# A small attention's scores from 32 rows of a head, in place of block-diagonal keys filled by DMAs

## The chip, the cores and the metric

One core of one Trainium2 chip runs the whole kernel. The metric is the device time of one execution in microseconds (us), as the median of three runs. The engines are PE (TensorE, matmuls), DVE (VectorE), ACT (ScalarE), POOL (GpSimd) and SP (SyncE, which here only issues DMAs).

## The reference, cut to what matters

```python
x = x + _L0_conv_ref(_gn(x), ...)      # group norm; attention in 8x8 windows, 16 heads of 32
t = _to_tokens(x)                      # 16 images of 256 tokens, 128 channels
t = t + _L1_attn_ref(_ln_t(t), ...)    # attention over 256 tokens, 8 heads of 16
t = t + _L1_ffn_ref(_ln_t(t), ...)     # 8 experts, the best 2 for each token

def _L1_attn_ref(x, w_qkv, b_qkv, w_out, b_out):     # B, N, C, H, DH = 16, 256, 128, 8, 16
    qkv = (x @ w_qkv + b_qkv).reshape(b, n, 3, H, DH)
    q, k, v = [jnp.transpose(qkv[:, :, i], (0, 2, 1, 3)) for i in range(3)]
    attn = jax.nn.softmax(jnp.einsum('bhqd,bhkd->bhqk', q, k) * c ** -0.5, axis=-1)
    out = jnp.einsum('bhqk,bhkd->bhqd', attn, v)
    return jnp.transpose(out, (0, 2, 1, 3)).reshape(b, n, c) @ w_out + b_out
```

The change is in `attn`'s first einsum, the scores of the second attention.

## The kernel before

The two attentions are one pipeline over 16 images, and the experts follow. An iteration `i` of the pipeline works on eight images at once, each in another stage (`LAGS`, L344): X normalises image i+2, G makes the first attention's queries, keys and values of image i+1, A is the first attention of image i, M (image i-1) makes the first residual sum, its layer norm and the second attention's queries, keys and values, Bm (image i-2) is the second attention, R (i-3) its output and the second layer norm, L and K (i-4, i-5) route the tokens to experts and write them to the tensor `slots` with indirect DMAs (L573, POOL). Each engine has its own program, written out by hand: in every iteration it walks through eight steps n = 0 to 7 (a head of Bm in each), and what it does in a step, and in which order, is fixed. Engines meet through semaphores alone, so an engine that waits holds up all that stands behind it in its own program. The image number j counts from 0 below. In the first five and last five iterations some stages have no image.

A product in full precision is made of rounded parts: a value is split into a high part in type fp32r and a low part, the rest. For the second attention, M makes the keys at n = 5 and 6 (PE L1254 into the bank pM; ACT L637 writes the high part of `kst1`, DVE L928 the low part), and the queries at n = 6 and 7 (ACT L666 writes `q1`, DVE L902 puts the low part over the rows 64 and up). The columns of the weight matrix are laid out twice on the host, so that a group g of four heads has its 64 rows in rows 0 to 63 and again in 64 to 127: rows 0 to 63 of `q1` keep the high part, rows 64 to 127 the low.

A head has 16 rows. To take one head's scores out of products over all 128 rows, its keys stand in a tile that is zero in every other head's rows: `kbd1[par]`, one for each parity of the image, 128 x 4096 elements, set to zero once (POOL L506) and filled by SP with eight DMAs for each image (L434), one for each block of 16 rows. SP issues them when the low part is done (`m_klo`), and PE waits for all eight (L1173, `k1_dma`) before the first head of the next iteration. A head then takes four matmuls (L1179): two halves of 128 queries by two parts of the keys, each over 128 rows and 256 columns, into pSB for even n and pSA for odd n.

What stands around them in PE's program: at n = 0 and 4 the first attention's scores follow (L1198, 64 matmuls of 32 rows and 64 columns for pSA and pTA); at n = 0 the projections, the transposes of an earlier head (L1210, after POOL's L539), and the transposes of the first attention's fourth unit (L1295, after POOL's L547) come ahead of head 1. DVE takes a head's row maxima (L937), ACT the exponentials (L695), DVE the reciprocals (L829), POOL the scaling (L539). In step 6 POOL issues four indirect DMAs of K's image (L573) between two of its scalings.

At the start, SP issues the loads of the constants, and ACT waits for all of one group (`d_c1`, L719) before it scales and rounds the second attention's weights (L721, L723); DVE makes their low part (L1016) and finishes the group norm's statistics, and only then comes to image 0's first attention (L952).

## Time and profile before

| | us |
|---|---|
| median of 3 runs (786.25 to 789.47) | 787.8 |
| the profiled execution's own time | 789.49 |
| its span, from the first to the last instruction | 786.7 |
| busy: PE / DVE / ACT / POOL | 617.4 / 542.1 / 507.0 / 472.6 |
| attentions, about | 0 to 625 |
| experts and output, about | 625 to 787 |

Busy time is what an engine spent in its own instructions; the waits for semaphores are the rest. In a timeline each row has a start and a length in us, the engine, the source line, the operation with its output and input tile and their shape, and how many instructions were merged in it (x4: four). The bracket at the end gives how long the engine was idle just before, and who ended that idle time; "issue" is idle time that ended with nothing that the profile shows, as for a DMA whose landing it could not match. A matmul's length holds its way through the array, so two that follow each other overlap. PEclk is the granted TensorE clock as a part of full speed: 1.00 is 2.4 GHz and 0.50 is 1.2 GHz; a value between is a stretch with both.

### The profile page before, as it was taken

The page shows a single profiled execution, that of the slowest core. Times are in us where ns is not written, and L with a number is a line of the kernel's source. Part 1 is how long each engine was busy: PE and PEld are TensorE (multiplying, and loading weights), DVE is VectorE, ACT ScalarE, POOL GpSimd, SP SyncE. Part 2 cuts the span into 40 slices and gives each one's busy share as a digit, 9 for nine tenths or more (in the row PEclk, how much of TensorE's full clock was granted, in tenths as well). Part 3 has the DMA queues.
Part 4 walks back from the last instruction along what each step waited for, and adds up shares of the span by engine and source line. Part 5 has one row for each costly group of instructions (what it writes and reads, how often), then busy time and mean ns, then how long its engine had stood idle before and what let it go on. Part 6 is the DMA issues. An engine that isn't in the chain of part 4 may idle for free. (4 is left out here: it accounts for less than half of the span.)

```text
span 786.7 us, 19818 instructions
## 1 busy us (share of the span) xinstructions
PE 617.4 (78%) x6838; PEld 522.7 (66%) x6838; DVE 542.1 (69%) x1593; ACT 507.0 (64%) x1427; POOL 472.6 (60%) x524
## 2 busy tenths in 40 slices
PE   3677988888888898898988888887665099999910
PEld 2566877777767777687777767766544088888810
DVE  5666667889888897878889888894443255656622
ACT  3455878877787776877877787765551066666600
POOL 6354646565776856667585775755643426666645
PEclk9698999999999999999999999999885599999975
DMA  7002113031330413214041230412552123333248
GB/s 217 10 2 35 17 20 83 22 90 24 88 78 35 108 20 91 54 58 109 9 104 25 87 83 36 102 26 79 163 173 83 48 56 90 88 90 85 78 128 220
DMA packets 54217, 59.25 MB, mean 75 GB/s; under 512 B 10370, under 2 KB 49410, under 8 KB 53602
## 3 DMA queue, kind: packets, MB, share of 16 engines
q1 hardware_dynamic: 44918, 45.65, 23.1%
q0 software_dynamic: 4544, 9.38, 3.5%
q10 hardware_dynamic: 4656, 2.95, 1.3%
q8 instruction: 55, 0.90, 0.5%
q14 instruction: 44, 0.36, 0.1%
HBM read 36.00 MB, written 28.64 MB: 82 GB/s over the span
## 5 line engine op out<-in xcount | busy, mean ns | idle before, releaser
L539 POOL TENSOR_TENSOR pb<-pb,rcb 128x512 f32<-128x512 f32 x128 | 152.3, 1190 | 166.1 <-DVE rcb L829 165.5
L584 POOL DMA_INDIRECT ysl<-yo,dst x78 | 74.8, 959 | 59.4 <-DVE yo L1111 43.5
L695 ACT ACTIVATE pb<-pSB,mxb 128x256 f32<-128x256 f32 x128 | 59.6, 470 | 52.6 <-DVE mxb L937 51.8
L1210 PE MATMUL pTB<-ident,pb 128*128 128x128 f32 x512 | 83.0, 287 | 12.3 <-ACT ptb L709 8.8
L547 POOL TENSOR_TENSOR pa<-pa,rca 128x512 f32<-128x512 f32 x64 | 67.3, 1051 | 29.7 <-DVE rca L1002 29.7
L709 ACT ACTIVATE ptb<-pTB 128x512 f32<-128x512 f32 x128 | 77.1, 602 | 4.8 <-PE pTB L1210 4.8
L695 ACT ACTIVATE pb<-pSA,mxb 128x256 f32<-128x256 f32 x128 | 59.8, 476 | 30.0 <-DVE mxb L937 29.8
L573 POOL DMA_INDIRECT slots<-rec,slot x64 | 63.2, 988 | 17.5 <-issue 17.1
L1210 PEld LDWEIGHTS pTB<-ident,pb 128*128 128x128 f32 x512 | 60.4, 146 | 16.7 <-issue 10.9
L715 ACT ACTIVATE pta<-pTA 128x512 f32<-128x512 f32 x64 | 38.5, 602 | 45.0 <-PE pTA L1295 44.7
L937 DVE TENSOR_REDUCE mxb<-pSB 128x2 f32<-128x512 f32 x64 | 43.8, 685 | 25.9 <-PE pSB L1179 25.6
L1179 PE MATMUL pSB<-kbd,q 128*128 128x256 f32 x256 | 46.7, 306 | 18.5 <-issue 16.6
L1295 PE MATMUL pTA<-ident,pa 128*128 128x128 f32 x256 | 42.8, 294 | 18.1 <-POOL pa L547 15.0
L1085 DVE COPY xs<-pG 128x256 f32<-128x256 f32 x39 | 16.6, 425 | 55.7 <-PE pG L1364 55.7
L1179 PEld LDWEIGHTS pSB<-kbd,q 128*128 128x128 f32 x256 | 36.7, 196 | 26.9 <-issue 24.5
L1270 PE MATMUL pOA<-pta,v 128*64 128x64 f32 x1024 | 45.8, 234 | 7.2 <-ACT t2f L677 5.6
L992 DVE TENSOR_REDUCE sma<-pa 128x8 f32<-128x512 f32 x64 | 43.6, 682 | 11.0 <-ACT pa L685 10.1
L980 DVE TENSOR_TENSOR pa<-pa,mxa 128x512 f32<-128x512 f32 x64 | 51.0, 796 | 0.3
L1138 PE MATMUL pG<-xnh,w0h 128*128 128x256 f32 x120 | 41.7, 348 | 10.9 <-ACT v L654 5.7
L1270 PEld LDWEIGHTS pOA<-pta,v 128*64 128x64 f32 x1024 | 37.2, 143 | 18.6 <-issue 14.6
L1179 PE MATMUL pSA<-kbd,q 128*128 128x256 f32 x256 | 49.0, 316 | 0.0
L937 DVE TENSOR_REDUCE mxb<-pSA 128x2 f32<-128x512 f32 x64 | 43.8, 684 | 6.9 <-PE pSA L1179 5.8
(214 smaller groups left out, 1953.2 us busy)
## 6 DMA issues: line engine op xcount, KB each, us to landing
slots<-sel_dram SPq DMA_DIRECT2D x16, 1040.0 KB
kbd<-kst SPq DMA_DIRECT2D x128, 64.0 KB
xt<-slots SPq DMA_DIRECT2D x39, 130.0 KB, 2.2
xch<-x_ch_dram SPq DMA_DIRECT2D x4, 512.0 KB, 6.2
xt<-x_tok_dram SPq DMA_DIRECT2D x16, 128.0 KB, 2.8
xch<-t SPq DMA_DIRECT2D x16, 128.0 KB, 2.0
fw<-f_dram SPq DMA_DIRECT2D x1, 2048.0 KB, 9.3
yc<-ysl SPq DMA_DIRECT2D x8, 256.0 KB, 9.2
```

The source lines that it names most:

```text
L539: pool.tensor_tensor(pb[:, b, :, :], pb[:, b, :, :], rcb[:, b, :].unsqueeze(2).to_broadcast([128, 2, TOK]), ALU.mult).then_inc(sb_nrm, 1)
L547: pool.tensor_tensor(pa[:, u, :, :], pa[:, u, :, :], rca[:, b, :].unsqueeze(2).to_broadcast([128, 8, WIN]), ALU.mult).then_inc(sa_nrm, 1)
L573: pool.indirect_dma_start(slots, bass.IndirectOffsetOnAxis(ap=slot[:, K.par, k, s:s + 1], axis=0), rec[:, K.par, s, k, :], None).then_inc( ...
L584: pool.indirect_dma_start(ysl, bass.IndirectOffsetOnAxis(ap=dst[:, t % YB, n:n + 1], axis=0), yo[:, t % YB, n, :], None).then_inc(y_dma[t ...
L695: last = a.activation(pb[:, b, qc, :], (pSB, pSA)[n % 2][:, qc * TOK:(qc + 1) * TOK], ACT.Exp, bias=mxb[:, b, qc:qc + 1], accum_out=smb[:, ...
L709: a.activation(ptb[:, (J.j * BU + k) % PTBUFS, :, :], pTB[:, :].rearrange("p (a b) -> p a b", a=2), ACT.Copy).then_inc(tb_ev, 1)
L937: v.tensor_reduce(mxb[:, b1, :], bank[:, :].rearrange("p (a k) -> p a k", a=2), AX.X, ALU.max, negate=True).then_inc(sb_max, 1)
L980: v.tensor_tensor(pa[:, u, :, :], pa[:, u, :, :], mxa[:, b, :].unsqueeze(2).to_broadcast([128, 8, WIN]), ALU.subtract).then_inc(sa_sub, 1)
L992: v.tensor_reduce(sma[:, b, :], pa[:, u, :, :], AX.X, ALU.add).then_inc(sa_sum, 1)
L1179: mm = pe.matmul((pSB, pSA)[n % 2][:, qc * TOK:(qc + 1) * TOK], q1[:, Bm.par, n // 4, qc * 128:(qc + 1) * 128], kbd1[Bm.par][:, part, n // ...
L1210: mm = pe.transpose(pTB[:, kc * TOK + qc * 128:kc * TOK + (qc + 1) * 128], pb[:, k % PBUFS, qc, kc * 128:(kc + 1) * 128], ident[:, :])
L1270: mm = pe.matmul(pOA[WIN * jj:WIN * jj + WIN, w * WIN:(w + 1) * WIN], v0[:, J.par, w, jj, u, :, :].rearrange("p a d -> p (a d)"), pta[:, u ...
```

## The change

The queries and keys of a head are put in 32 neighbouring rows: 16 rows of one copy and 16 of the other. Head 4g + r has rows 32r to 32r + 31. In `q1` the first 16 of them hold the high part and the last 16 the low part; `k1` has the same 16 dimensions in both halves, once as high parts and once as low parts (`part`). A head's scores are then four matmuls over 32 rows, where before they were four over 128, with the same number of columns. The tiles `kst1` and `kbd1` go, with the setting to zero and the eight DMAs for each image, and PE's wait for them; `k1` has a buffer for each parity. The rows are put in order on the chip: four ACT activations and one copy make `w1p` from `w1s`, and the biases are loaded in sixteen DMAs of 16 rows where there were two. [...] ACT writes 0 or the rounded value, and DVE subtracts that from the value in all 128 rows.

```diff
-C0_DMAS, C1_DMAS, F_DMAS = (2 + NCH) * 16, 8 * 16, 16
+C0_DMAS, C1_DMAS, F_DMAS = (2 + NCH) * 16, 22 * 16, 16
...
+        w1p = sa_("w1p", [C, W1COLS])
...
-        kst1 = sa_("kst1", [128, 2, 2, TOK], f32r)
-        kbd1 = [sa_(f"kbd1_{p}", [128, 2, 2, 4, TOK], f32r) for p in range(2)]
+        k1 = sa_("k1", [128, 2, 2, 2, TOK], f32r)
...                                                              # SP, constants
-            sp.dma_start(bq1s[:, :], bq1).then_inc(d_c1, 16)
-            sp.dma_start(bk1s[:, :], bk1).then_inc(d_c1, 16)
+            for r in range(4):
+                for t in range(2):
+                    rows, of_head = slice(PAD1 * r + D1 * t, PAD1 * r + D1 * t + D1), slice(64 * t + D1 * r, 64 * t + D1 * r + D1)
+                    sp.dma_start(bq1s[rows, :], bq1[of_head, :]).then_inc(d_c1, 16)
+                    sp.dma_start(bk1s[rows, :], bk1[of_head, :]).then_inc(d_c1, 16)
...                                                              # SP, an iteration
-                if M is not None:
-                    wait(sp, m_klo, M.j + 1)
-                    if M.j < 2:
-                        sp.wait_ge(z_k1, M.j + 1)
-                    for h in range(8):
-                        rows = slice(D1 * h, D1 * h + D1)
-                        sp.dma_start(kbd1[M.par][rows, :, :, h % 4, :].bitcast(f32), kst1[rows, :, :, :].bitcast(f32))\
-                          .then_inc(k1_dma[M.par], 16)
...                                                              # POOL
-                if X is not None and X.j in (2, 3):
-                    pool.memset(kbd1[X.par][:, :, :, :, :].bitcast(f32), 0.0).then_inc(z_k1, 1)
...                                                              # ACT
-                        wait(a, k1_dma[(M.par + 1) % 2],
-                             (M.half + M.par) * 128 if M.j > 0 else 0)
+                        wait(a, sb_mm, (M.j - 1) * BU)
                         for g in range(2):
-                            last = a.activation(kst1[:, 0, g, :], pM[:, g * TOK:(g + 1) * TOK], ACT.Identity,
+                            last = a.activation(k1[:, M.par, 0, g, :], pM[:, g * TOK:(g + 1) * TOK], ACT.Identity,
                                                 bias=bk1s[:, g:g + 1])
...
                             last = a.activation(q1[:, M.par, g, :], pM[:, g * TOK:(g + 1) * TOK], ACT.Identity,
-                                                bias=bq1x[:, g:g + 1])
+                                                scale=is_low[:, 0:1], bias=bq1l[:, g:g + 1])
...
                     a.wait_ge(d_c1, C1_DMAS)
-                    a.activation(w1s[:, 0:QK1], w1s[:, 0:QK1], ACT.Copy, scale=SCALE1).then_inc(c_w1s, 1)
+                    for k in range(2):
+                        for t in range(2):
+                            a.activation(w1p[:, k * QK1:(k + 1) * QK1].rearrange("p (g r t d) -> p g r t d", g=2, t=2, d=D1)
+                                         [:, :, :, t, :],
+                                         w1s[:, k * QK1:(k + 1) * QK1].rearrange("p (g t r d) -> p g t r d", g=2, t=2, d=D1)
+                                         [:, :, t, :, :], ACT.Copy, scale=(SCALE1, 1.0)[k])
+                    a.activation(w1p[:, 2 * QK1:], w1s[:, 2 * QK1:], ACT.Copy).then_inc(c_w1s, 1)
                     a.wait_ge(c_w1s, 1)
-                    a.activation(w1h[:, :], w1s, ACT.Copy).then_inc(c_w1h, 1)
+                    a.activation(w1h[:, :], w1p[:, :], ACT.Copy).then_inc(c_w1h, 1)
...                                                              # DVE
-                            last = v.scalar_tensor_tensor(q1[64:, M.par, g, :], pM[64:, g * TOK:(g + 1) * TOK],
-                                                          bq1x[64:, g:g + 1], q1[64:, M.par, g, :].bitcast(f32),
+                            last = v.scalar_tensor_tensor(q1[:, M.par, g, :], pM[:, g * TOK:(g + 1) * TOK],
+                                                          bq1x[:, g:g + 1], q1[:, M.par, g, :].bitcast(f32),
                                                           ALU.add, ALU.subtract)
...
                     group_variance(GN_PARTS[1], 2)
+                    v.wait_ge(d_c0, C0_DMAS)
+                    v.tensor_reduce(is_low[:, :], ident[:, :].rearrange("p (r t d) -> p t r d", t=2, d=D1)[:, 1, :, :],
+                                    AX.XY, ALU.add).then_inc(z_low, 1)
+                    v.wait_ge(z_low, 1)
+                    v.wait_ge(c_bq, 1)
+                    v.tensor_tensor(bq1l[:, :], bq1x[:, :], is_low[:, :].to_broadcast([C, 2]), ALU.mult).then_inc(z_low, 1)
...                                                              # PE
                             pe.wait_ge(m_qlo, Bm.j + 1)
-                            pe.wait_ge(k1_dma[Bm.par], Bm.half * 128 + 128)
...
+                        r, g = PAD1 * (n % 4), n // 4
                         for qc in range(2):
                             for part in range(2):
                                 mm = pe.matmul((pSB, pSA)[n % 2][:, qc * TOK:(qc + 1) * TOK],
-                                               q1[:, Bm.par, n // 4, qc * 128:(qc + 1) * 128],
-                                               kbd1[Bm.par][:, part, n // 4, n % 4, :],
+                                               q1[r:r + PAD1, Bm.par, g, qc * 128:(qc + 1) * 128],
+                                               k1[r:r + PAD1, Bm.par, part, g, :],
                                                start=(part == 0), stop=(part == 1))
```

## Rows read from the trace of the kernel before

**Rows 1.** Waits of all engines: engine, tile, line, what ended them; total us, times, longest
```profile
PE pSB L1179 <- issue: 16.6, 15, 3.0
```
**Rows 2.** Timeline, an image in the steady part, step 6 to head 1
```profile
462.52 3.79 SPq L434 DMA_DIRECT2D kbd<-kst  x6
...
463.60 1.38 POOL L539 TENSOR_TENSOR pb<-pb,rcb 128x512 f32<-128x512 f32 x1 [1.55 <-DVE rcb L829]
...
465.15 1.08 POOL L573 DMA_INDIRECT slots<-rec,slot  x1 [0.17 <-issue]
...
468.37 0.71 PE L1179 MATMUL pSB<-kbd,q 128*128 128x256 f32 x4 [0.61 <-issue]
...
471.06 1.04 POOL L547 TENSOR_TENSOR pa<-pa,rca 128x512 f32<-128x512 f32 x1
...
472.16 0.66 PE L1295 MATMUL pTA<-ident,pa 128*128 128x128 f32 x4 [0.95 <-POOL pa L547]
...
472.57 0.73 PE L1179 MATMUL pSA<-kbd,q 128*128 128x256 f32 x4
...
473.14 0.28 PE L1138 MATMUL pG<-xnh,w0h 128*128 128x256 f32 x1
...
473.51 0.67 DVE L937 TENSOR_REDUCE mxb<-pSA 128x2 f32<-128x512 f32 x1
```
**Rows 3.** Timeline, PE at head 0 of images 6, 7 (with its next row) and 11
```profile
265.70 0.72 PE L1179 MATMUL pSB<-kbd,q 128*128 128x256 f32 x4 [0.58 <-issue]
...
299.72 0.71 PE L1179 MATMUL pSB<-kbd,q 128*128 128x256 f32 x4 [1.65 <-issue]
300.37 0.27 PE L1198 MATMUL pSA<-k,q 32*64 32x64 f32 x2
...
435.56 0.71 PE L1179 MATMUL pSB<-kbd,q 128*128 128x256 f32 x4 [0.77 <-issue]
```
**Rows 4.** Windows: stretch, length, busy us (x instructions) of PE, PEld, DVE, ACT, POOL, PEclk, DMA share, GB/s
```profile
73.00:80.00 7.00, 6.49 (x61) 5.77 (x54) 4.41 (x10) 4.09 (x13) 3.53 (x5) 0.51 0.01 2
...
301.00:305.50 4.50, 4.50 (x57) 4.24 (x50) 4.10 (x6) 2.49 (x7) 4.48 (x8) 0.62 0.47 190
...
564.00:575.00 11.00, 10.10 (x54) 8.27 (x55) 3.20 (x14) 5.37 (x17) 5.74 (x8) 0.53 1.03 318
```
**Rows 5.** Timeline, head 0 of image 2 (no routing stage yet)
```profile
134.69 0.71 PE L1179 MATMUL pSB<-kbd,q 128*128 128x256 f32 x4 [1.60 <-issue]
...
136.16 0.47 ACT L695 ACTIVATE pb<-pSB,mxb 128x256 f32<-128x256 f32 x1 [0.43 <-DVE mxb L937]
```
**Rows 6.** Timeline, head 0 of image 15, the last
```profile
564.19 0.94 PE L1179 MATMUL pSB<-kbd,q 128*128 128x256 f32 x4 [2.98 <-issue]
...
564.78 1.06 POOL L539 TENSOR_TENSOR pb<-pb,rcb 128x512 f32<-128x512 f32 x1
...
567.55 1.08 PE L1210 MATMUL pTB<-ident,pb 128*128 128x128 f32 x4 [0.71 <-ACT ptb L709]
```
**Rows 7.** Timeline of the start
```profile
2.13 6.35 SPq L389 DMA_DIRECT2D posr<-pos_dram  x16
...
16.22 0.43 SPq L406 DMA_DIRECT2D rbs<-rb_dram  x1
...
21.74 0.42 ACT L721 ACTIVATE q<-q 128x256 f32<-128x256 f32 x1 [0.18 <-DMA rbs<-rb_dram]
22.19 0.84 ACT L723 ACTIVATE w1h<-q 128x768 fp32r<-128x768 f32 x1
23.07 1.19 DVE L1016 TENSOR_TENSOR w1l<-q,w1h 128x768 fp32r<-128x768 f32 x1 [0.81 <-ACT w1h L723]
...
24.89 0.69 DVE L952 TENSOR_TENSOR pa<-pSA,bias 128x512 f32<-128x512 f32 x1
```
**Rows 8.** Timeline, the first attention's transposes of image 1, early in the pipeline
```profile
53.44 0.66 PE L1295 MATMUL pTA<-ident,pa 128*128 128x128 f32 x4 [0.73 <-POOL pa L547]
```
**Rows 9.** DMA issues: KB of one, median us from issue to landing
```profile
xch<-t SPq DMA_DIRECT2D x16, 128.0 KB, 2.0
```

## What the change will do to the time

> **What bounds the kernel now.** First the page: no engine is full over the span, so the order of waits sets the time. Then the list of waits: the longest by far is POOL's for DVE's reciprocals, but that is an engine with time to spare; what the change touches is PE's wait before a head's scores, 16.6 us in 15 cases that end with "issue" [rows 1]. These are the starts of head 0 of an image, one for each, and what is due there is the landing of the eight DMAs that fill the block-diagonal keys.
>
> Then the timeline around one such place [rows 2]. SP issues the eight DMAs one after another (six in 3.79 us), until 466.3; PE has nothing to do from 467.8 and starts head 0 at 468.37. But a little later it stops again, for 0.95 us, for POOL's L547. POOL has had no pause since 463.60: a scaling, four indirect DMAs 1.26 us apart, two scalings. Nothing of that chain hangs on head 0 of the new image. Behind it head 1's scores start at 472.57 and end at 473.30, and DVE takes their maxima at 473.51, only 0.21 us later. So in an undisturbed image of the steady part an earlier head 0 brings 0.21 us at most; PE would meet POOL's chain earlier and wait there.
>
> Undisturbed is the word that counts. From head 0 of image 11 to that of image 12 it is 32.8 us (435.56 to 468.37); from image 6 to 11 it is 169.9 us for five images [rows 3], 5.4 us more than at 32.9 each. The landing of image 7's keys was a microsecond late (wait of 1.65 us), and 1.6 us behind it, at the end of the first attention's 32x64 scores, the granted clock fell to the lower level, 1.2 GHz; in the windows view the mean clock from 301 to 305.5 is 0.62 [rows 4]. Between 70 and 580 us there are eight such falls (the first and last stand in [rows 4]), most of them within 3 us of a wait for keys.
>
> **The change part by part.** The sum is made against the profiled execution, span 786.7, own time 789.5; that is 1.7 above the median 787.8, to which I then add the difference.
>
> *Start, +3.8 (3.0 to 5.2).* SP gets 14 DMAs more ahead of the last one that ACT waits for (L406, issued at 16.22). The sixteen loads of 8 rows took 6.35 us of issue, 0.40 each; a 128-row load takes 0.43 with a gap. So 14 cost 5.6 to 6.6, and L406 goes out at 22.3. It landed 5.5 us after its issue while the queues were full of the constants (ACT's wait ended at 21.74 [rows 7]); by 22 these are through and I take 2.0, the median of the 128 KB copies of [rows 9]: 24.3, 2.6 us late. ACT then has four activations of 128 elements and one of 256 where it had one of 256 (0.42). With 0.2 a piece in a row that is 0.7 more. DVE's low part (L1016) waits for it, and DVE adds a reduction and a multiplication to its list, about 0.2 us each with their semaphores (its L804 to L952 are of that size, 0.17). That makes 2.6 + 0.7 + 0.4 = 3.7, with the extra gaps 3.8. DVE is directly in front of image 0's first attention at 24.89, whose softmax passes from engine to engine with all of them waiting, so nothing hides it.
>
> *The zeroing of 2 tiles on POOL, -0.7 (-1.5 to 0).* The first lies in idle time; the second, 3.5 us at 46.5, holds up image 1's first scaling, for which PE waited 0.73 us [rows 8].
>
> *Head 0 of images 0 to 3, -4.3 (-5.9 to -3.0).* Before image 4 POOL has no slot DMAs ahead of this place, and head 0 is late for everyone: PE waited 1.85, 1.38, 1.60 and 1.08 us, 5.9 in all; in [rows 5] is the third. DVE would follow fully, but ACT had only 0.43 us idle there, and about 0.6 more in the next 2.5 us. So I take 1.85 for image 0, where ACT itself idled 1.7 us, and 0.9, 1.0 and 0.6 for the others. What is late next is ACT, with the evictions of the first attention's values ahead of its exponentials.
>
> *The clock, -1 in images 0 and 1 (-2 to 0), -3 in images 4 to 14 (-5.4 to 0).* Falls that follow the wait for keys go; but in each image PE's idle time moves to the wait for POOL, which becomes 1.5 us long, so falls may come there. I take half of the 5.4 us and a little more for the late landing, which can't recur.
>
> *The matmuls, +3 (0 to +6.7).* Their number and columns stay. Rows in use change from 128 to 32. What the trace has of 32-row matmuls is the first attention's: from the last of head 0's four (300.15: 299.72 + 0.71 less one length, 0.28) to the first 32x64 one it is 0.22 us, where a 128-row matmul follows the same four after 0.12 (473.02 to 473.14) [rows 2, 3]. So going into another tiling costs 0.1 us. For coming out no row stands alone; I take 0.06, between nothing and the 0.1 of going in. At n = 0 and 4 the change of tiling is paid already, at n = 5 to 7 PE has pauses; at heads 1 to 3 it runs without one behind POOL's chain. 3 heads x 14 images x 0.16 = 6.7, at worst; I take under half, since DVE's own chain is nearly as long as PE's.
>
> The Trainium skill says in "TensorEngine Tiling (Array Packing)", Tiling Modes, that changing the tiling mode drains the engine, and changing only the tile doesn't. This speaks against the change: by it each of the eight heads is entered and left with a drain, where six of them were not. By that rule the trace agrees, 0.22 against 0.12 us, and the drain is a small one. Without any drain the sum would be 3 us lower, 779.6.
>
> *The last image, -3 (-5.0 to -1.6).* Its wait is the longest, 2.98 us, and here the chain of waits runs through it. Without it head 0 starts at 561.2. But head 7 of the image before waits for POOL, whose four DMAs and scaling end at 565.84, so these transposes (L1210) move from 567.55 to 565.95 only: 1.6 us [rows 6]. From 564 to 575 the clock was at its lower level with PE busy for 10.1 of 11 us [rows 4]; L1210's four took 1.08 us there and about 0.66 at the upper. If the clock stays up, some 3.4 us more; half a chance of that, rounded down. The low parts of the queries (DVE, 64 rows to 128) have the same number of columns and stay as long; SP's freed 5 us per image only make the loads behind them earlier.
>
> Sum: 3.8 - 0.7 - 4.3 - 1 - 3 + 3 - 3 = -5.2. The profiled execution would take 784.3, the median **782.6 us**.
>
> **The rivals.**
> *A, the clock stays up throughout.* For it: the falls stood behind the waits that go. Against it: the idle time doesn't go, it moves. Clock terms at their ends (-2, -5.4, last image -5.0), no cost for the tiling: 3.8 - 0.7 - 4.3 - 2 - 5.4 - 5 = -13.6, 774.
> *B, the wait goes over to POOL and nothing else comes of it.* For it: 0.95 us in [rows 2] at POOL's L547 in images 4 to 6 and 10 to 13. No clock term, last image -1.6: 3.8 - 0.7 - 4.3 + 3 - 1.6 = +0.2, 788.
> *C, slower: the clock falls in nearly each image.* For it: falls came right behind the 32x64 matmuls, in which a small part of the array works, and the change makes eight more groups like that in each image, beside a POOL wait of 1.5 us. Against it: images 4 to 6 and 10 to 12 had as much idle time in two pieces and the 32x64 matmuls between, and kept the upper level. Price: the 2.1 us by which the image that began at 299.72 was longer than 32.8, for some 8 images that had none: +17 on B, 805. It decides from 4 more falls on.
> *D, slower: a head's four weight loads are no longer hidden,* as they all go to the same 32 rows. Before, the four in 128 rows were hidden (0.12 us from one matmul to the next), and so were the 32x64 ones, so I give it little. Price: if a matmul starts only when the one before it has ended, it is 0.28 us from one to the next in place of 0.12 [rows 2], four times for each of 42 heads on PE's chain: +27 on the sum without its tiling term (779.6), 807. It needs 0.2 us a head to turn the sign. The Trainium skill has the rule in "TensorE: Matmul & The Clock Gate", Part 3: loads overlap with running matmuls only in other row groups; but the full-height matmuls of [rows 2] share all row groups too, and at 0.12 us they overlap.
>
> **How the numbers follow.** Forecast 0.40, A 0.15, B 0.25, C 0.13, D 0.07. A change under 0.5%, 3.9 us, can't be told from none here, so faster is below 783.9. The forecast's own range is 778 to 788, and three quarters of it would be faster: 0.30 + A 0.15 + B 0.04 = 0.49. Slower, above 791.7: C and D 0.20, 0.05 from B and the forecast with the tiling cost at its end: 0.25. The same: 0.26. The range, 773 to 798, leaves out C and D, 0.20.
>
> **What would show it.** Start: image 0's L952 at 28.7 instead of 24.89, with ACT's wait at L719 ending near 24.3. Head 0: no wait at L1179, and at L1295 a wait for POOL near 1.5 us in images 4 to 13, with 32.8 us an image there. Tiling: PE's gap from L1179 to the row behind it 0.16 us longer. Clock: the number of falls between 70 and 580 us, fewer than eight; more than eight is C. The last image: L1210 1.6 us or more nearer to head 7. I am wrong if the start's delay is swallowed before image 1, or if the steady images change by more than 0.3 us at the upper clock.

## The result: 847.4 us, slower by 7.3%

The changed kernel takes 847.36 us (median; 842.09 to 852.15), the one before 792.56 us in ten runs (the 787.8 us above were its first three): 1.0725 times as long, 95% interval 1.0674 to 1.0776. The forecast was 782.6 us in a range of 773 to 798, so it missed in sign and by far more than its range. The profiled execution has a span of 845.1 us against 786.7. (Medians here and below are over all runs; ratios leave out runs that were disturbed, so the two need not agree to the last tenth.)

The page shows where. After, the span, and the granted clock in 40 slices, in tenths of 2.4 GHz:

```profile
span 845.1 us, 19705 instructions
...
PEclk9578999998879797969788796977765569999975
```

The kernel before, the same row:

```profile
PEclk9698999999999999999999999999885599999975
```

Before, the clock is up in every slice from 5 to 28. After, from slice 10 on nearly every second slice holds a stretch at the lower level. The windows view gives these stretches for two images (columns as in [rows 4]), and ahead of them image 3, which has none:

```profile
171.00:206.00 35.00, 31.81 (x393) 25.59 (x394) 29.59 (x84) 27.94 (x86) 23.55 (x27) 1.00 0.13 48
206.00:216.00 10.00, 10.00 (x58) 8.07 (x60) 4.34 (x13) 4.97 (x15) 6.28 (x10) 0.50 0.00 0
216.00:243.00 27.00, 25.24 (x334) 20.13 (x326) 22.51 (x66) 20.67 (x64) 15.91 (x17) 0.99 0.17 61
400.00:411.00 11.00, 11.00 (x68) 8.67 (x69) 5.24 (x16) 5.04 (x15) 6.76 (x10) 0.53 0.01 1
411.00:438.00 27.00, 24.43 (x323) 19.66 (x322) 22.56 (x63) 21.24 (x64) 16.34 (x17) 1.00 0.17 62
```

At 0.50 TensorE is busy all the time (10.00 of 10 us) and gets through 58 matmuls, while VectorE idles more than half. At full clock it has short pauses again (busy for 25.24 of 27 us). The pattern is the same in each of images 4 to 13, the last of which has two such falls. Head 0 in the timeline, images 0, 4, 14 and 15, and around images 9 and 10 what lies between head 0 and head 1 (scores are L1181 now, the second attention's transposes L1212, the first's L1297):

```profile
77.47 0.73 PE L1181 MATMUL pSB<-k,q 32*128 32x256 f32 x4
...
200.97 0.73 PE L1181 MATMUL pSB<-k,q 32*128 32x256 f32 x4
...
394.79 0.73 PE L1181 MATMUL pSB<-k,q 32*128 32x256 f32 x4
399.24 0.66 PE L1297 MATMUL pTA<-ident,pa 128*128 128x128 f32 x4 [1.14 <-POOL pa L538]
399.82 0.73 PE L1181 MATMUL pSA<-k,q 32*128 32x256 f32 x4
400.48 0.48 PE L1140 MATMUL pG<-xnh,w0h 128*128 128x256 f32 x1
...
432.90 0.73 PE L1181 MATMUL pSB<-k,q 32*128 32x256 f32 x4
434.71 0.66 PE L1212 MATMUL pTB<-ident,pb 128*128 128x128 f32 x4
437.37 0.66 PE L1297 MATMUL pTA<-ident,pa 128*128 128x128 f32 x4 [1.16 <-POOL pa L538]
...
588.72 0.73 PE L1181 MATMUL pSB<-k,q 32*128 32x256 f32 x4
...
621.64 0.73 PE L1181 MATMUL pSB<-k,q 32*128 32x256 f32 x4
622.97 0.63 PE L1212 MATMUL pTB<-ident,pb 128*128 128x128 f32 x4 [0.59 <-ACT ptb L699]
...
625.10 0.63 PE L1212 MATMUL pTB<-ident,pb 128*128 128x128 f32 x4 [0.84 <-ACT ptb L699]
```

No head 0 has a wait in front any more; the wait for the keys is gone, as the change says. From 394.79 to 432.90 it is 38.1 us, where it was 32.8 ([rows 2, 3], 435.56 to 468.37). The fall comes at 400, just behind the wait of 1.14 us for GpSimd. In these ten images the kernel before has four falls of 3.4 us (in 7, 8, 9 and 13), the changed one eleven of 10.2 or 13.7 us; the mean clock from 70 to 580 us is 0.96 before and 0.88 after. Head 0s of before stood at 71.55, 199.82, 533.61 and 564.19 us, so the 58.4 us of the two spans divide as follows:

| part | before | after | difference |
|---|---|---|---|
| start to head 0 of image 0 | 71.55 | 77.47 | +5.9 |
| images 0 to 3 | 128.3 | 123.5 | -4.8 |
| images 4 to 13 | 333.8 | 387.8 | +54.0 |
| image 14 | 30.6 | 32.9 | +2.3 |
| image 15 and the experts | 222.5 | 223.5 | +1.0 |

### The profile page after: what moved, and what is told of

The parts are those of the page before. It is cut to its first block and busy times, and to the rows that moved or that the text cites. A ratio compares the mean times of both kernels' runs of the same rounds, so it can differ in the third digit from the quotient of the medians.

```text
span 845.1 us, 19705 instructions
## 1 busy us (share of the span) xinstructions
PE 710.2 (84%) x6838; PEld 571.3 (68%) x6838; DVE 532.0 (63%) x1595; ACT 511.8 (61%) x1431; POOL 465.7 (55%) x522
## 5 line engine op out<-in xcount | busy, mean ns | idle before, releaser
L530 POOL TENSOR_TENSOR pb<-pb,rcb 128x512 f32<-128x512 f32 x128 | 151.3, 1182 | 217.4 <-DVE rcb L825 216.8
L1212 PE MATMUL pTB<-ident,pb 128*128 128x128 f32 x512 | 95.5, 317 | 7.0 <-ACT ptb L699 5.7
L538 POOL TENSOR_TENSOR pa<-pa,rca 128x512 f32<-128x512 f32 x64 | 66.7, 1042 | 43.9 <-DVE rca L998 43.9
L1212 PEld LDWEIGHTS pTB<-ident,pb 128*128 128x128 f32 x512 | 65.6, 159 | 18.2 <-issue 11.4
L1297 PE MATMUL pTA<-ident,pa 128*128 128x128 f32 x256 | 43.5, 297 | 20.9 <-POOL pa L538 18.4
L1140 PE MATMUL pG<-xnh,w0h 128*128 128x256 f32 x120 | 50.1, 417 | 12.7 <-ACT v L644 6.1
L1181 PE MATMUL pSB<-k,q 32*128 32x256 f32 x256 | 54.7, 339 | 0.0
L1272 PE MATMUL pOA<-pta,v 128*64 128x64 f32 x1024 | 50.9, 251 | 2.9 <-ACT pta L705 0.7
L1272 PEld LDWEIGHTS pOA<-pta,v 128*64 128x64 f32 x1024 | 41.7, 158 | 16.1 <-issue 12.4
L1181 PE MATMUL pSA<-k,q 32*128 32x256 f32 x256 | 52.2, 327 | 0.0
L1181 PEld LDWEIGHTS pSB<-k,q 32*128 32x128 f32 x256 | 40.1, 216 | 13.0 <-issue 6.6
L1297 PEld LDWEIGHTS pTA<-ident,pa 128*128 128x128 f32 x256 | 31.7, 152 | 25.4 <-POOL pa L538 21.6
L976 DVE TENSOR_TENSOR pa<-pa,mxa 128x512 f32<-128x512 f32 x64 | 48.6, 760 | 0.3
```

The source lines that it names most:

```text
L530: pool.tensor_tensor(pb[:, b, :, :], pb[:, b, :, :], rcb[:, b, :].unsqueeze(2).to_broadcast([128, 2, TOK]), ALU.mult).then_inc(sb_nrm, 1)
L538: pool.tensor_tensor(pa[:, u, :, :], pa[:, u, :, :], rca[:, b, :].unsqueeze(2).to_broadcast([128, 8, WIN]), ALU.mult).then_inc(sa_nrm, 1)
L1181: mm = pe.matmul((pSB, pSA)[n % 2][:, qc * TOK:(qc + 1) * TOK], q1[r:r + PAD1, Bm.par, g, qc * 128:(qc + 1) * 128], k1[r:r + PAD1, Bm.par, ...
L1212: mm = pe.transpose(pTB[:, kc * TOK + qc * 128:kc * TOK + (qc + 1) * 128], pb[:, k % PBUFS, qc, kc * 128:(kc + 1) * 128], ident[:, :])
L1272: mm = pe.matmul(pOA[WIN * jj:WIN * jj + WIN, w * WIN:(w + 1) * WIN], v0[:, J.par, w, jj, u, :, :].rearrange("p a d -> p (a d)"), pta[:, u ...
L1297: mm = pe.transpose(pTA[:, jj * 128:(jj + 1) * 128], pa[:, u, 2 * jj:2 * jj + 2, :].rearrange("p h k -> p (h k)"), ident[:, :])
```

## The experiments

Three explanations stood open. **Rows**: matmuls over 32 of 128 rows keep the clock up less well. **Switches**: each head now takes TensorE from the full array to 32-row tiles and back, and it runs dry at each. **Wait**: the pause that was in two pieces is in one, in front of L1297.

### Taking away one or the other

Full rows in the changed kernel, nothing else:

```
-  q1[r:r + PAD1, Bm.par, g, ...], k1[r:r + PAD1, Bm.par, part, g, :]
+  q1[:,          Bm.par, g, ...], k1[:,          Bm.par, part, g, :]
```

> The kernel after the change (847 us), with one thing put back: the second attention's score matmuls read all 128 rows of q1 and of k1 instead of the 32 of their head. Transfers, waits and the order are those of after. (The scores are then of four heads mixed: this part of the computation is changed.) Theory R, the granted clock falls because matmuls over 32 rows keep less of TensorE's array at work: the half-speed stretches of images 4 to 13 go away but for a few short ones, the period between two images' first heads falls from 38.1 back to 32 to 33.5 us, and the kernel takes 785 us (780 to 795). Theory W, the clock falls because TensorE's idle time has been gathered into one wait of 1.15 us for GpSimd in front of the transposes of head 1: the wait is still there, the periods stay at 38, and the kernel takes 845 us (838 to 852). Theory T, it falls because every switch between the 32-row tiles and the full array lets TensorE run dry: here the switches are gone too, so T expects what R expects, with the next head's transposes following the last score matmul after 0.12 us instead of 0.22.

Measured: 797.75 us, 1.0058 of before (1.0011 to 1.0105). The 50 us are gone, with the wait still in place. But the clock still falls at that wait in each of images 4 to 13, as no theory said. The windows of three of them:

```profile
239.00:243.00 4.00, 2.87 (x14) 2.87 (x15) 2.62 (x6) 2.38 (x7) 4.00 (x7) 0.58 0.00 0
243.00:273.00 30.00, 26.89 (x376) 23.08 (x374) 25.48 (x75) 23.53 (x74) 19.05 (x21) 1.00 0.16 55
307.00:318.00 11.00, 9.84 (x61) 8.73 (x64) 5.68 (x16) 6.05 (x21) 7.75 (x11) 0.54 0.02 8
345.00:349.00 4.00, 3.16 (x15) 3.05 (x15) 2.68 (x5) 2.37 (x6) 4.00 (x7) 0.57 0.00 0
```

Seven of the ten falls are over within 4 us, as at 239 and 345, and three last some 10 us; after the change all ten last 10 to 14. (The profiled execution took 805.46 us, the longest of ten; in others fewer may be long.) The wait brings the fall, then, and with the 32-row scores behind it the clock stays down longer. Their switches go with them here; they are taken apart below.

The 32-row scores, with their switches, in the kernel before, which has its keys' transfers and its waits:

> The kernel before the change (792 us), with one thing of the change in it: its score matmuls read 32 rows, of q1 and of the block-diagonal keys, instead of 128. The transfers of the keys, the wait for them and everything else are those of before. (The scores lack the terms of the rows left out: this part of the computation is changed.) Theory R and theory T: half-speed stretches of 10 us and more in most of the images from 4 on, periods of about 38 us, and 840 us (825 to 850). Theory W: the idle time of TensorE stands as before, in front of head 0 and of head 1, the clock is that of before, and the kernel takes 790 to 797 us: the before, plus 0 to 0.2 us for each of 42 heads for the switches.

Measured: 830.09 us (824.62 to 834.36). So some 37 us come without the change's longer wait, but most of them in few images: four of images 0 to 13 take 38 to 40 us. The windows view of this run in one of them, and TensorE ahead of the fall in the timeline:

```profile
316.00:329.00 13.00, 13.00 (x74) 10.20 (x74) 7.65 (x20) 6.58 (x21) 8.08 (x11) 0.50 0.16 65
```

```profile
314.10 0.71 PE L1180 MATMUL pSB<-kbd,q 32*128 32x256 f32 x4 [1.93 <-issue]
```

Here the pause in front was 1.93 us. No length of it decides alone, though: the image that begins at 424.43 fell with pauses of 0.45 and 0.95 us, and the next, at 464.31, kept the clock with 0.64 and 0.94. That image shows something else. The row of this run, then that of an image without a fall in the kernel before:

```profile
464.31:497.90 33.59, 30.81 (x388) 24.91 (x389) 28.46 (x79) 26.09 (x80) 23.26 (x27) 1.00 0.27 65
```

```profile
435.56:468.37 32.81, 28.77 (x389) 24.58 (x389) 28.59 (x79) 25.82 (x80) 23.11 (x27) 1.00 0.26 66
```

At full clock an image takes 33.6 us with 32-row scores, against 32.8 to 33.0: TensorE is busy for 2.0 us more, and some 0.7 of them lengthen the image.

Then the wait: eight filler matmuls in it, once in an image, and 32 rows everywhere.

```
+  if n == 0 and K is not None:
+      for f in range(8):
+          pe.matmul(pTA[:, 0:256], w0h[:, 0:128], w0h[:, 0:256], start=True, stop=True)
   wait(pe, sa_nrm, J.j * AU + (u + 1))
```

> The kernel after the change, with eight filler matmuls (128 rows, 256 columns, result overwritten by the transposes behind them) put into TensorE's wait of 1.15 us for GpSimd, in front of the transposes of head 1, once in an image; nothing else. At full clock eight take about 0.9 us, so they fit into the wait. Theory W: the clock no longer falls behind that wait, periods back to 32 to 33.5 us, and 785 us (778 to 800). Theories R and T: the rows and the switches of the other 7 heads are unchanged, the stretches stay in most images, 835 to 855 us.

Measured: 799.33 us, 1.0120 of before (1.0081 to 1.0159). Images 5 to 11 keep the full clock:

```profile
235.42:470.63 235.21, 223.76 (x2773) 181.80 (x2772) 195.57 (x554) 183.33 (x554) 162.77 (x182) 1.00 0.14 50
```

Filling the wait helps as much as full rows do. Neither pure theory stands: "rows" expected 835 or more here, "wait" expected 845 in the first run. The ten long falls need both; either alone leaves few of them.

Last, full rows only in heads 0 to 2, around the place of the fall:

> The kernel after the change, with the score matmuls of heads 0 to 2 of each image over all 128 rows and those of heads 3 to 7 over 32 (the scores of heads 0 to 2 are of four heads mixed). The half-speed stretches of images 4 to 13 begin between heads 0 and 1. If rows decide, and those around the fall do: 785 to 800 us, the stretches gone. If rows decide by their sum over an image: a part of it, 800 to 830 us. If the wait alone decides (W): 845 us.

Measured: 796.23 us, 1.0054 of before (1.0011 to 1.0098), as with all heads. So what stands next to the wait decides, and not the sum over an image. (Short falls are left in images 6 to 11; images 4, 5 and 12 have none, and images 5 and 12 take 32.9 us with the wait of 1.15 us in place.)

### Taking the wait away by its cause

GpSimd reaches L538, for which TensorE waits, behind four slot DMAs and behind L530, which nobody needs yet. The edit exchanges the two in step 7.

```
+  if A is not None and n == 7:
+      normalise pa (wait sa_rcp, multiply, sa_nrm)
   if Bm is not None:
       normalise pb (wait sb_rcp, multiply, sb_nrm)
-  if A is not None and n % 2 == 1:
+  if A is not None and n in (1, 3, 5):
       normalise pa
```

> The kernel after the change with two operations of GpSimd exchanged in step 7 of an image: the first attention's last weights (pa) are normalised before the second attention's (pb), not behind them. So pa, for whose normalisation TensorE waits 1.15 us in front of the transposes of head 1, comes 1.05 us earlier; pb is needed only some 3 us later. Nothing is computed otherwise. Joint theory (from the runs so far: the fall needs both the 32-row matmuls and the wait between heads 0 and 1, and taking either away is enough): no half-speed stretches of 10 us in images 4 to 13, periods of 32 to 33.5 us, 790 us (783 to 800). Theory R, the rows alone: the stretches stay, 835 to 850 us. Against the run with eight filler matmuls (799 us) this one is faster by up to 1 us an image if the wait is really gone, and equal to it if another wait comes in its place.

Measured: 800.18 us, 1.0073 of before (1.0038 to 1.0109). Head 0 and the first attention's transposes of this run, the lines moved by three:

```profile
403.19 0.73 PE L1184 MATMUL pSB<-k,q 32*128 32x256 f32 x4
...
406.73 0.63 PE L1300 MATMUL pTA<-ident,pa 128*128 128x128 f32 x4 [0.22 <-POOL pa L530]
```

The windows view from 206 to 500 us:

```profile
206.00:500.00 294.00, 277.02 (x3484) 223.45 (x3483) 252.35 (x709) 234.78 (x706) 206.54 (x231) 1.00 0.14 51
```

The wait of 1.14 is down to 0.22, and images 4 to 11 run at full clock, all but the first with 32.8 us (image 3 had one fall of 10 us, behind a wait of 0.54 us; the combined run below has the same wait there and no fall). Nothing was filled in or removed; two GpSimd operations changed places, and 47 us went. The Trainium skill describes in "TensorE: Matmul & The Clock Gate", Part 1, how a wait for a DMA that recurs in every piece of work throttles TensorE again in each, and advises to restructure the loop so that it stays warm. The waits there are of 3 to 5 us. In that the fall recurs with the wait the trace agrees: a recurring 1.14 us wait and a fall in each image, a 0.22 us wait and none beside it in images 5 to 12. But here it took no more than 1.14 us. How long the clock then stays down is another matter: 32-row scores beside the wait made it 10 to 14 us where full rows mostly had 3.4.

The start by itself: the order of heads is laid out with the inputs, which takes away the 14 transfers and ScalarE's copies.

```
-  a = a.reshape(a.shape[:-1] + (2, 1, 64))
+  a = a.reshape(a.shape[:-1] + (2, 4, 1, 16))
```

> The kernel after the change with the order of heads in w1 and the query and key biases laid out where the kernel's inputs are put together, instead of by 14 more transfers of biases and five more operations of ScalarE at the start; everything in an image is that of after. If the start costs what the trace of after shows (6 us up to image 0's head 0) and nothing of it is given back, 841 us (836 to 846) with the half-speed stretches of images 4 to 13 as in after. If an earlier start is given back because the images then run closer to their waits, 847 us.

Measured: 846.06 us. Of the 6 us at the start 1.3 are seen at the end, within the scatter of the runs.

Both edits together, and the exchange alone in the kernel before:

> Both of the last two edits. If the costs of the change are its start and the falls of the clock, and both are gone: 783 us (776 to 790), faster than before the change. If what is left (the switches between tile sizes, 0.3 us a head) weighs more than the shorter heads 0 of images 0 to 3 and the freed waits: 790 to 800 us.

> The kernel before the change with the exchange on GpSimd alone. Its TensorE waits 0.95 us for the same normalisation at the same place. If that wait was on the path that sets an image's period, it goes and the period falls by 0.6 to 0.95 us in 13 images: 782 us (778 to 787). If head 0's wait for the keys' transfers only takes it up, 792 us. Against the last run this tells what the change itself is worth once its two costs are gone: equal times would say nothing.

Measured: 795.67 us, 1.0052 of before (1.0018 to 1.0086), and 793.34 us, 0.9976 (0.9940 to 1.0013). The other start took 4.5 us off (800.2 to 795.7), but the intervals of the two runs overlap, and one of the two profiled executions had the fall in image 3. With both costs away the change is not faster than the kernel before. In the kernel before the exchange halves the wait, from 0.95 to 0.5 us, which then ends with VectorE, and brings nothing.

### What is left, and switches against rows

The next two runs ask why the 795.7 us don't fall under the kernel before.

```
+  for f in range(3): pe.matmul(pTA[:, 0:128], ident, ident)     # last image, ahead of each head's transposes
   ...
+  for f in range(10): pe.matmul(pTA[:, 0:128], ident, ident)
   ... totals of the routing ...
+  for f in range(24): pe.matmul(pTA[:, 0:128], ident, ident)
```

> The kernel with the exchange on GpSimd and the weights' order laid out ahead (796 us), plus filler matmuls where TensorE waits at the end: three small ones (128x128 by 128 columns) in front of each head's transposes in the last image, 10 ahead of the totals of the routing and 24 behind them, while the first token rows are fetched (waits of 5.5 and 12.6 us). It spent 75 us at the half clock there against 44 us before the change. If that stretch is what keeps it from being faster than before (it stands level with before up to image 15's head 0, 565.7 against 565.6 us): 786 us (781 to 791). If the fillers only get in the way of the heads, 795 to 800 us.

> The kernel before the change with the same filler matmuls at the end. Its experts begin at the half clock too (44 us up to 632.8), so part of the gain is open to it as well: 788 us (784 to 793). The distance to the last run is what the change is worth with all of its costs taken away: 0 to 4 us.

Measured: 795.05 us (782.73 to 808.72), ratio 0.9970 (0.9924 to 1.0016), and 793.57 us, 0.9999 (0.9969 to 1.0029). Inconclusive for the first, whose runs lie 26 us apart; no gain for the second.

> The kernel with the exchange on GpSimd and the weights' order laid out ahead (periods of 32.8 us at full clock), its score matmuls over all 128 rows (scores of four heads mixed). At full clock in both, the difference of the steady periods is what the switches between 32-row tiles and the full array cost. If they cost what the rows of after show (0.3 us a head for five of eight heads): the period falls to 31 to 31.5 us and the kernel takes 775 us (768 to 782). If only what I had forecast (0.16 us a head), 32 us and 785 us. If TensorE does not set the period here: 32.8 us and 790 to 796 us.

Measured: 777.48 us, 0.9806 of before (0.9773 to 0.9838), the fastest of all, but no version to use, since its scores are not the reference's. The windows of the same 33 us and of the last images, first of the run with 32-row scores (795.7 us), then of this one (whose profiled execution, 782.89 us, was the longest of its four):

```profile
395.00:428.00 33.00, 31.15 (x392) 25.13 (x391) 28.39 (x80) 26.41 (x80) 23.47 (x27) 1.00 0.14 52
485.00:509.00 24.00, 22.44 (x217) 17.47 (x219) 17.09 (x44) 15.10 (x45) 15.09 (x17) 0.72 0.19 67
567.00:642.00 75.00, 45.13 (x189) 33.21 (x190) 25.95 (x133) 21.77 (x60) 29.62 (x40) 0.50 0.21 75
```

```profile
395.00:428.00 33.00, 29.05 (x408) 24.81 (x397) 28.62 (x79) 26.28 (x81) 23.43 (x27) 1.00 0.14 50
485.00:501.00 16.00, 13.14 (x188) 10.93 (x190) 13.51 (x34) 12.61 (x37) 12.83 (x16) 1.00 0.17 68
583.00:628.00 45.00, 16.03 (x66) 12.09 (x67) 15.24 (x86) 6.55 (x12) 17.20 (x25) 0.51 0.21 69
```

In the steady part the 32-row scores keep TensorE busy 2.1 us longer (31.15 against 29.05), 0.26 us a head. Yet the period is 32.8 us in both. All of TensorE's extra work is hidden there, unlike in the kernel before with 32-row scores. Of the 12.1 us between the two spans 2.4 come up to image 4, 5.9 in images 12 to 14 and 3.8 behind head 0 of image 15: the 32-row run loses the clock from 485 on and is at 0.50 for 75 us before the experts are under way, the other for 45.

Then 64 rows in the changed kernel, and the switches put back beside full rows:

> The kernel after the change with score matmuls over 64 rows instead of 32 (the scores of two heads mixed); everything else as in after, switches between tile sizes included. If the switches (TensorE running dry at each) keep the clock down: 845 us as in after. If the rows do, by degrees: between the 798 us of 128 rows and 847 us, with fewer or shorter half-speed stretches, 815 to 835 us; if there is a point that 64 rows already pass, 800 us.

Measured: 843.53 us (842.72 to 849.74), like 32 rows, with the same stretches:

```profile
397.00:408.00 11.00, 11.00 (x67) 8.40 (x68) 5.64 (x17) 5.11 (x15) 7.44 (x10) 0.53 0.01 1
408.00:435.00 27.00, 24.40 (x323) 19.80 (x323) 22.18 (x65) 21.27 (x64) 15.74 (x17) 1.00 0.18 62
```

```
+  pe.matmul((pSB, pSA)[n % 2][:, 0:64], q1[r:r + PAD1, ..., 0:128],
+            k1[r:r + PAD1, ..., 0:64], start=True, stop=True)
   for qc in range(2): ... four matmuls over 128 rows ...
```

> The kernel after the change with score matmuls over all 128 rows (scores of four heads mixed; that run took 798 us), and ahead of each head's four one small matmul over 32 rows (64 columns, overwritten by them): so each head has the switch to 32 rows and back, as in after, but four matmuls over all rows. If the switches keep the clock down: stretches of 10 us at the half clock in every image from 4 on and 840 us (830 to 850). If the small number of rows under the score matmuls does: 800 us (795 to 808), the small matmuls adding some 0.1 us a head where nothing hides them.

Measured: 824.13 us (four runs, two at 816 to 818 and two at 830 to 831), between the two expectations. The clock tells more than the time. The windows of two images, one without a fall and one with:

```profile
239.00:243.00 4.00, 2.88 (x30) 2.31 (x31) 3.11 (x7) 3.12 (x9) 4.00 (x7) 1.00 0.00 0
243.00:270.00 27.00, 25.75 (x301) 21.44 (x295) 22.82 (x70) 20.41 (x64) 16.69 (x19) 1.00 0.15 54
...
417.00:431.00 14.00, 13.48 (x76) 11.04 (x77) 6.39 (x19) 5.54 (x16) 8.09 (x11) 0.51 0.01 1
```

The switches are all there, and the wait (1.13 us at 274.27), but only three of images 4 to 13 have a long fall, the number of the run with full rows alone, and four have none. So switches by themselves don't hold the clock down as the 32-row scores did. (The small matmul is some work of its own, which no run takes apart from the switch.) What they cost is time: 33.9 us for an image without a fall, where full rows in heads 0 to 2 alone gave 32.9 with the same wait, the small matmul's own 64 columns included.

> The same small matmul over 32 rows ahead of each head's scores, in the kernel with the exchange on GpSimd, the weights' order laid out ahead and scores over all rows (777 us, periods of 32.8 us). With 32-row scores that kernel takes 796 us with the same periods of 32.8 us up to image 11; the 18 us lie in falls of the clock in the last images and in the experts. If the switches bring those falls: 790 to 798 us. If the rows do: 777 to 782 us.

Measured: 788.18 us, 0.9929 of before (0.9895 to 0.9963), 10.7 over the run without the switches, and not by the clock, whose mean in the profiled executions is 0.924 against 0.915. These two lie only 4.2 us apart in their spans. Head 0s of images 1 and 4 lie 97.3 us apart, where it was 94.7, and images 5 to 12 take 33.1 instead of 32.8 each. The window in the steady part:

```profile
399.00:432.00 33.00, 31.40 (x398) 26.08 (x397) 27.62 (x80) 26.25 (x80) 23.26 (x27) 1.00 0.15 50
```

So it is the rows, as far as these runs can tell, that hold the clock down, and 64 did so as much as 32; the switches cost time where TensorE's time counts. The Trainium skill says in "TensorEngine Tiling (Array Packing)", Tiling Modes, that a change of tiling mode drains the engine. By that rule the trace agrees: 2.1 us more of TensorE's busy time in 33 us with 32-row scores, and 2.35 us (31.40 against 29.05) with small matmuls that bring the switches and 64 columns a head.

> The kernel with the exchange on GpSimd and the weights' order laid out ahead (796 us), with filler matmuls (three of 128x128 by 128 columns a head) in the images that have no projections of the first attention beside them any more (13 to 15), and 10 and 24 at the totals of the routing. Its half-speed stretches lie there, from 485 us on. If they go, 783 us (778 to 790), faster than before the change; if the fillers cost what they bring, 793 to 798 us.

Measured: 809.64 us, 1.0212 of before (1.0169 to 1.0255): the fillers cost 14 us. Its row in the windows view, from the end of image 12 into image 13, the first with fillers:

```profile
486.00:520.00 34.00, 30.93 (x253) 24.12 (x253) 18.99 (x49) 15.87 (x46) 16.49 (x18) 0.65 0.12 45
```

The clock fell all the same (0.65), and images 12 to 14 took 3.5, 3.8 and 2.8 us longer than without the fillers: work at the lower level, added where TensorE has little idle time. No correct version of the change was found that beats the kernel before.

## Why the prediction was wrong

**The clock: wrong, and this is the miss.** The step put -1 and -3 us on it and argued that the idle time only moves. It does move: the wait for GpSimd is 1.13 to 1.16 us in images 5 to 12, where 1.5 was forecast. But the clock was then taken as a matter of idle time alone. Instead of giving back 3 us, images 4 to 13, which had four falls of 3.4 us, got eleven of 10.2 or 13.7 us and took 54.0 us more. Rival C named what happened, thin matmuls next to a longer wait, and had two errors. Its chance of 0.13 rested on images 4 to 6 and 10 to 12, which kept the clock with as much idle time and 32x64 matmuls; these had 0.95 us at that wait, not 1.15, and 128-row scores behind it, and the first run shows that even where the clock falls such scores mostly bring it back within 4 us. And its price, 2.1 us an image, came from the short falls of before [rows 3]; now an image with one long fall takes 38.1 to 39.7 us, 5.3 to 6.9 over 32.8. With its sign of 4 more falls C came true in its direction, at 805 us; the kernel took 42 more.

**The matmuls: the place was right, the size too small.** From the first attention's transposes to the scores behind them (L1297 to L1181, 399.24 to 399.82) it is 0.58 us, against 0.41 before (472.16 to 472.57): 0.17 us going into the 32-row tiles, forecast 0.1. From the scores to the next 128-row matmul it is 0.66 (399.82 to 400.48), less the 0.57 of [rows 2] (472.57 to 473.14): 0.09 coming out, forecast 0.06. The 0.26 a head agree with the 2.1 us an image of the windows. The step counted heads 1 to 3 alone and took under half of that, since VectorE's own chain is nearly as long. Where the waits are as in the kernel before and the clock holds, an image is 0.7 us longer (33.6 against 32.8 to 33.0), about three times 0.26, and not half of that. Only with GpSimd's exchange all of it is hidden: 32.8 us with TensorE busy for 29.05 or for 31.15 of 33 us. What sets the period there isn't shown. In the changed kernel itself the term can't be read, as each of images 4 to 13 has a fall.

**The start: mis-sized, by the loads.** Forecast +3.8, less 0.7 for the zeroing, whose wait, at 53.44 us, lies ahead of image 0's head 0; measured +5.9 up to there. The timeline of after:

```profile
23.60 0.43 SPq L410 DMA_DIRECT2D rbs<-rb_dram  x1
...
26.52 0.91 ACT L713 ACTIVATE w1p<-q 128x128 f32<-128x128 f32 x4 [4.23 <-DMA rbs<-rb_dram]
...
30.54 0.69 DVE L948 TENSOR_TENSOR pa<-pSA,bias 128x512 f32<-128x512 f32 x1
```

The last load went out at 23.60, not 22.3, and landed 2.9 us later, not 2.0, so ACT begins 4.8 us later than before, where 2.6 was forecast. From there to L948 it is 4.0 us against 3.15 [rows 7], 0.9 more where 1.2 was forecast; in it are ACT's five pieces and DVE's two for `is_low`, the factor that is 0 in the high rows and 1 in the low ones. L948 comes at 30.54 instead of 28.7 (24.89 before). One pair of executions says little on the rest of the way: over the seven kernels with this start L948's row comes at 30.0 to 32.1 and image 0's head 0 at 74.2 to 77.5 us; over the four with that of before, at 24.9 to 27.0 and 71.6 to 73.8.

**Images 0 to 3: near in the sum, not in its parts.** Forecast -4.3 for head 0 and -1 for the clock, measured -4.8. The matmuls' cost is in it: with full rows in the changed kernel the same four images take 121.4 us (head 0 from 76.79 to 198.14) in place of 123.5, both without a fall, so 2.2 us. The freed waits and the two falls that went (6.8 and 3.4 us long, at 73.0 and 103.7) gave back some 7 us, then, where 5.3 was forecast. No run takes the two apart.

**The last image: its wait was freed, and the clock took more.** The sign for it was the way from head 7 of image 14 to its transposes (L1210, in the changed kernel L1212). Head 7 before and after:

```profile
557.73 0.72 PE L1179 MATMUL pSA<-kbd,q 128*128 128x256 f32 x4
```

```profile
619.07 0.74 PE L1181 MATMUL pSA<-k,q 32*128 32x256 f32 x4
```

To the transposes it is 9.82 us before (567.55 in [rows 6]) and 6.03 after (625.10): 3.8 us nearer, more than the 1.6 without the clock's part. But image 14, in which this lies, still took 2.3 us more, and image 15 with the experts 1.0. The clock fell for 10.2 and 6.8 us in image 14, where it fell for 3.4 before, and it was down for 65 us from 625.9, where it was for 10 and 44. The forecast of -3 had half a chance of a clock that stays up.

**Rival D: excluded.** The four score matmuls take 0.73 us, as the four of head 1 did before (0.71 to 0.73), so weight loads in the same 32 rows are hidden. A and B fell with the clock term.

## What to carry to other kernels

Where a change makes matmuls use fewer rows, look at the recurring waits beside them before anything else: a wait of about a microsecond that costs a short fall of the clock behind full-height matmuls can cost one of 10 us and more behind thin ones. Price such a fall by an image in which TensorE runs at half speed, not by the short falls of a kernel that mostly holds its clock. And check by the windows of a steady image whether TensorE's time shows in the period before a gain or a cost in TensorE's time is counted; then move the operation that the wait is for, since filling the wait with idle work took 48 us off in one place and added 14 in another.

## What the runs showed of the hardware

- The same wait of 1.15 us came with 3.4 us at 1.2 GHz in seven of ten images with 128-row scores and some 10 in the other three, and with 10 to 14 us in all ten with 32-row or 64-row scores. With a wait of 0.22 us no fall stood beside it in images 5 to 12.
- Four matmuls over 32 rows with four loads in the same rows take 0.73 us, as over 128 rows; going into the 32-row tiles costs 0.17 us, coming out 0.09.
- Fourteen transfers more, of 16 rows of biases each, put the last load 7.4 us later (16.22 to 23.60), 0.53 us for each.
